# The value bias folded into the output bias, and half of the head copies given to ScalarE

### What is the reference?

```python
q = (query @ Wq + bq).reshape(B, T, H, Dk)
k = (key @ Wk + bk).reshape(B, S, H, Dk)
v = (value @ Wv + bv).reshape(B, S, H, Dv)
scores = jnp.einsum('bthd,bshd->bhts', q / sqrt(Dk), k) + causal_mask
attn = jax.nn.softmax(scores, axis=-1)
ctx = jnp.einsum('bhts,bshd->bthd', attn, v).reshape(B, T, H * Dv)
out = ctx @ Wo + bo
x = _layernorm(x + out)
```

### What does the change do?

The value bias is no longer added in the copy of the heads. Once, behind the first mixer pass, TensorE multiplies it, broadcast over the rows, with the output weights (eight matmuls into `pvb`), and VectorE adds the product to the row of the output bias. The copy of an even half is now done by ScalarE, behind both sets of exponentials of its step and ahead of the tanh and copies for the experts; VectorE keeps the copy of an odd half, at the same place and size. Each half has a semaphore of its own. Some one-time semaphores are merged.

```diff
@@ TensorE
             def b_pv(b, p):
                 if half:
-                    pe.wait_ge(sem["headsT_sb"], upto("headsT_sb", b, p - 1))
+                    pe.wait_ge(sem["headsT0_sb"], upto("headsT0_sb", b, q))
...
             def b_wo(b, q):
-                if q == 0 and not later(b):
-                    pe.wait_ge(sem["wo_in"], 16)
-                pe.wait_ge(sem["headsT_sb"], upto("headsT_sb", b, 2 * q + 1))
+                pe.wait_ge(sem["headsT0_sb"], upto("headsT0_sb", b, q))
+                pe.wait_ge(sem["headsT1_sb"], upto("headsT1_sb", b, q))
...
+            def b_bias():
+
+                pe.wait_ge(sem["wo_in"], 16)
+                for j in range(NCH):
+                    ins = mm(pvb[:, 0:P], c_(f"bv{j}").to_broadcast([P, P]), wo[:, j, :], start=(j == 0), stop=(j == NCH - 1))
+                ins.then_inc(sem["bo_bank"], 1)
...
+                if A and not later(a):
+                    b_bias()
@@ ScalarE
+            def b_heads_T(b, p):
+
+                act.wait_ge(sem["pv"], upto("pv", b, p))
+                if p > 1:
+                    act.wait_ge(sem["wo"], upto("wo", b, p // 2 - 1))
+                elif later(b):
+                    act.wait_ge(sem["wo"], whole("wo", b - 1))
+                f(hT[:, 0:4, :], seqs(pvb[:]), ACT.Copy).then_inc(sem["headsT0_sb"], 1)
...
                         b_probs(b, s, 1)
                     if B and s == 0:
                         b_project(b, 20, 21)
+                    if B and s >= LAG and s % 2 == 0:
+                        b_heads_T(b, s - LAG)
                     if up_in(d, s - 1) is not None:
                         d_y(up_in(d, s - 1))
@@ VectorE
             def b_heads_T(b, p):
 
-                half = p % 2
...
-                V.tensor_tensor(hT[:, 4 * half:4 * half + 4, :], seqs(pvb[:]),
-                                c_(f"bv{4 * half}", 4).unsqueeze(2).to_broadcast([P, 4, T]),
-                                ALU.add).then_inc(sem["headsT_sb"], 1)
+                V.tensor_copy(hT[:, 4:8, :], seqs(pvb[:])).then_inc(sem["headsT1_sb"], 1)
+
+            def b_bias():
+                dve.wait_ge(sem["bo_bank"], 1)
+                V.tensor_tensor(brow["bo"], brow["bo"], pvb[:, 0:P], ALU.add).then_inc(sem["bo_all"], 1)
...
-                    if B and s >= LAG:
+                    if B and s > LAG and odd:
                         b_heads_T(b, s - LAG)
...
+                if A and not later(a):
+                    b_bias()
@@ GpSimd
             def a_x1_bo(a):
                 pool.wait_ge(sem["ln1_out"], whole("ln1_out", a))
+                if not later(a):
+                    pool.wait_ge(sem["bo_all"], 1)
```

### What did one profiled run look like?

One profiled execution on the slowest core, in us unless ns is written; L12 is line 12 of the kernel. 1 busy time (PEld: TensorE's weight loads), 2 busy tenths in 40 slices (PEclk: granted clock), 3 DMA queues, 4 the chain that ended last, 5 costly groups with the idle time before them and its releaser, 6 DMA issues. The chain is left out here.

```text
span 1583.6 us, 34587 instructions
## 1 busy us (share of the span) xinstructions
PE 1337.1 (84%) x11280; PEld 1088.3 (69%) x11280; DVE 1031.6 (65%) x2744; ACT 881.8 (56%) x3267; POOL 831.9 (53%) x988
## 2 busy tenths in 40 slices
PE   2879797989899998989888898989889899887552
PEld 1667676777777776777777776767777777776452
DVE  3566657565756767667776767766776767677335
ACT  3665555565665665565665655565655656454121
POOL 4343435553456545664566545564576545567244
PEclk9999899999999999999999999999999999999677
DMA  7000000032112212133122222123122222134573
GB/s 211 8 7 8 7 8 13 11 90 84 34 60 69 84 53 64 46 102 90 36 63 75 80 64 65 44 87 93 32 71 70 89 71 65 31 106 140 156 207 87
DMA packets 149426, 110.00 MB, mean 69 GB/s; under 512 B 12736, under 2 KB 144384, under 8 KB 149248
## 3 DMA queue, kind: packets, MB, share of 16 engines
q1 hardware_dynamic: 139328, 89.43, 19.3%
q0 software_dynamic: 8192, 16.79, 3.7%
q10 hardware_dynamic: 1728, 1.57, 0.3%
HBM read 73.14 MB, written 34.60 MB: 68 GB/s over the span
## 5 line engine op out<-in xcount | busy, mean ns | idle before, releaser
L1801 POOL TENSOR_TENSOR pr<-pr,ri 128x480 f32<-128x480 f32 x256 | 250.3, 992 | 269.9 <-DVE ri L1402 268.1
L1067 ACT ACTIVATE pr<-sE,nm 128x120 f32<-128x120 f32 x512 | 177.6, 359 | 298.3 <-DVE nm L1388 288.4
L702 PE MATMUL pvb<-pT,vv 120*64 120x128 f32 x2048 | 143.1, 283 | 44.7 <-DVE pT L1398 44.4
L1067 ACT ACTIVATE pr<-sO,nm 128x120 f32<-128x120 f32 x512 | 178.8, 381 | 0.0
L669 PEld LDWEIGHTS sE<-kT,qT 64*128 64x128 f32 x1024 | 127.9, 193 | 54.9 <-issue 54.9
L702 PEld LDWEIGHTS pvb<-pT,vv 120*64 120x64 f32 x2048 | 112.5, 139 | 74.2 <-DVE pT L1398 56.8
L1830 POOL DMA_INDIRECT sorted_x<-x,slot x128 | 128.4, 1003 | 49.1 <-issue 34.5
L669 PE MATMUL sE<-kT,qT 64*128 64x120 f32 x1024 | 151.8, 290 | 0.0
L669 PE MATMUL sO<-kT,qT 64*128 64x120 f32 x1024 | 151.8, 290 | 0.0
L528 PE MATMUL t<-ident_f,pr 128*120 128x128 f32 x1024 | 146.5, 290 | 1.1 <-POOL pr L1801 1.0
L711 PE MATMUL pvb<-wo,hT 128*128 128x128 f32 x1024 | 133.6, 285 | 13.3 <-DVE hT L1412 13.3
(11 more groups left out here) (383 smaller groups left out, 3601.7 us busy)
## 6 DMA issues: line engine op xcount, KB each, us to landing
wq<-in_w_e SPq DMA_DIRECT2D x232, 128.0 KB, 2.4
sorted_y<-yq SPq DMA_DIRECT2D x68, 256.0 KB, 2.5
xq<-sorted_x SPq DMA_DIRECT2D x58, 256.0 KB, 2.8
xt<-in_x SPq DMA_DIRECT2D x16, 256.0 KB, 3.0
sorted_x<-yq SPq DMA_DIRECT2D x16, 256.0 KB, 4.1
cT<-in_ctxT SPq DMA_DIRECT2D x16, 240.0 KB, 3.0
out_y<-y SPq DMA_DIRECT2D x48, 64.0 KB, 1.6
sorted_x<-x,slot POOLq DMA_INDIRECT x128, 2.3
```

What stands on the lines that cost most here:

```text
L702: ins = mm(pvb[r * DK:(r + 1) * DK, (k // 2) * T:(k // 2 + 1) * T], vv[:, q, h * DK:(h + 1) * DK], pT[:, 4 * r + k // 2, :], start=True, s ...
L1067: ins = f(pr[:, p % RING, r, i, :], score_banks[r][:, i * S:(i + 1) * S], ACT.Exp, bias=nm[:, p % 2, r, i:i + 1], accum_out=rsum[:, p % 2, ...
L1801: GP.tensor_tensor(pr[:, p % RING, r, :, :], pr[:, p % RING, r, :, :], ri[:, p % 2, r, :, :].to_broadcast([P, 4, S]), ALU.mult).then_inc(s ...
```

### How long did it take before?

| | before |
|---|---|
| median of 3 runs | 1586.12 us (1582.41 to 1586.73) |
| the profiled execution: its own time, its span | 1585.28 us, 1583.6 us |
| mean granted TensorE clock | 0.952 |
| TensorE (PE) busy | 1337.1 us, 84% |
| VectorE (DVE) busy | 1031.6 us, 65% |
| ScalarE (ACT) busy | 881.8 us, 56% |
| GpSimd (POOL) busy | 831.9 us, 53% |
| copy of the heads on VectorE, L1412 | 128 times, 87.7 us, 685 ns each |
| exponentials on ScalarE, L1067, the activations alone | 1024 times, 356.4 us |

### What was predicted before the run?

TensorE was taken as nearly the limit, waiting for a ring of ScalarE and VectorE. Steps 2 and 4 (20 us), step 8 (11) and bias (2) made 33 us, half counted: 16 us slower, 1602 us, range 1582 to 1620.

### What happened to the run time?

The kernel now needs 1.8% more time.

| | before | after |
|---|---|---|
| median of all runs | 1583.85 us (10 runs) | 1609.58 us (9 runs) |
| ratio, 95% interval | | 1.0176 [1.0154, 1.0198] |
| the profiled execution's span | 1583.6 us | 1606.8 us |
| mean granted TensorE clock | 0.952 | 0.958 |
| TensorE busy | 1337.1 us | 1339.2 us |

The kernel is 1.8% slower, by 25.7 us. VectorE lost 40 us of work and ScalarE gained 29 us, at nearly the same work and mean clock of TensorE. The time is in new waiting.

A forecast was written before the change was run, and what follows sets the result against it.

The forecast's parts named there:

- the sum of 16 us: Whole kernel: of 33 us of added delay half was counted, 16 us slower.
- the halving: Only half of the 33 us counted, since TensorE waits in only 65 places for some 128 steps.
- Taking the copy off VectorE uncovers idle time: Even steps: reciprocals behind VectorE's copy wait for exponentials anyway (1.19 us idle), so removing the copy moves little.
- The strongest way to the other side: VectorE's 0.69 us relief reaches 16 or more of 33 TensorE waits; about 1576 us; faster by over 0.3%: 0.16.
- Each copy delays the ring by up to 0.63 us: Steps 2 and 4: ScalarE's copy delays VectorE's next copy and maxima by up to 0.63 us, 20 us in all.
- Half of it is absorbed, as TensorE is late in the odd steps: Half of the 33 us counts, as TensorE waits in only 65 places and is late in odd steps.
- Step 6 was priced at nothing: The prediction gave terms for steps 2, 4 and 8 and none for step 6.
- Step 8 costs 0.7 us per group, 11 us: Step 8: ScalarE waits for the value product, then copies before freeing the key product's bank; 0.7 us per group, 11 us.
- The bias product costs 2 us once at most: The bias product costs 2 us at most, once in the kernel.

### Why was the prediction right, and where its sum was off?

**The main cause.** The attention of a group of four sequences runs in steps, and VectorE's maxima of a step, ScalarE's exponentials, and TensorE's scores for the next step form a ring. In steps 2 and 4 of each group ScalarE's copy of the heads stands behind the exponentials and ahead of what VectorE needs next: in step 2 the experts' tanh and the row sums of the mixer's norm, in step 4 the experts' tanh. VectorE copies the probabilities and takes the next maxima only behind these. Each copy pushes the next maxima back by 0.49 us, at full clock: the stretch behind step 2 grew from 5.74 to 6.23 us and that behind step 4 from 6.35 to 6.85 us, together 14.9 us over 16 groups. With ScalarE copying in these two steps only, the kernel took 1603.46 us beside 1584.83 (ratio 1.0125 [1.0103, 1.0146]); with ScalarE copying in the two other steps only, 1585.67 us (1.0010 [0.9996, 1.0023]). With all four copies moved to the end of their steps, behind those tanh and sums, on ScalarE still, it took 1585.34 us beside 1584.20 (1.0001 [0.9984, 1.0017]). So the loss is the place of the instruction in ScalarE's order, not the work. The copies of these two steps make 18.6 of the 25.7 us, and 14.9 us are seen in the two stretches behind them; the rest is told below.

**Forecast: slower, 1602 us, 1582 to 1620.** Measured 1609.58 us beside 1583.85, a ratio of 1.0176 [1.0154, 1.0198]. Direction and range held; the sum of 16 us was short of the 25.7 us. That it came this near is in part luck: two of its terms were too large, the halving was without ground, and about 7 us are of a kind that it did not have.

**"Taking the copy off VectorE uncovers idle time."** Right. The reciprocals behind VectorE's copy wait for the exponentials: the first one 0.28 us before and 1.05 us after, the second one 1.19 and 1.20 us. With the even copies left out on both engines the kernel took 1583.64 us beside 1584.20 (1.0008 [0.9992, 1.0024]). The strongest way to the other side, 16 of TensorE's waits for VectorE shortened by 0.69 us, did not happen. VectorE was busy 65% of the time and TensorE waited 44.4 us for it, and still the copy did not count, as behind it VectorE waited for ScalarE. In the Trainium skill, "Perfetto Trace Analysis", section Optimizing Scalar/DVE Operations, it says that "if DVE is saturated, offloading some work to Scalar (or even GPSIMD) may make sense". VectorE, the DVE of that page, was not saturated here at 65%, and the offload gained nothing.

**"Each copy delays the ring by up to 0.63 us."** The mechanism was right, the term mis-sized: 0.63 us was the length of such a copy in the trace, but what it adds to ScalarE's order is the distance from its start to the next start, 0.48 us (copy at 793.41, tanh at 793.89). In the Trainium skill, "ScalarE: Activation LUTs", section What ACT_TABLE_LOAD costs, activations that follow one another are said to overlap by about 93 ns; here the copy of 0.64 us overlaps its follower by 0.16 us, and the trace decides.

**"Half of it is absorbed, as TensorE is late in the odd steps."** This step failed. Steps 2 and 4 were priced at 20 us and halved to 10; they cost 14.9 us, at 0.49 us per step in nearly every group from the sixth on, with nothing absorbed. A count of TensorE's waits over the span (65 places in 128 steps) said nothing of these steps: TensorE can be behind in the value products and the ring of scores, maxima and exponentials still sets when the next maxima start. TensorE's wait for VectorE's probability copy grew from 44.4 us in 33 places to 55.5 us in 42.

**Step 6 was priced at nothing, without a reason.** That was nearly right. VectorE comes to its tanh 0.5 us later there too, but in the groups with a lower clock its maxima wait for TensorE's scores anyway (1.36 us before, 1.22 us after, in the same group). In groups of the later part at full clock the stretch behind step 6 had 5.87 to 5.92 us with VectorE's copy and 6.03 to 6.05 us with ScalarE's, some 0.15 us more (one group, with 6.84 us under either, is left aside).

**"Step 8 costs 0.7 us per group, 11 us."** Right in kind, too large: the stretch behind step 7 grew by 5.1 us in all, about 0.34 us per group, and the sum itself differs by up to 2 us between kernels with VectorE's copy there. The term counted ScalarE's later release of a bank and left out that TensorE already waited close behind it: 13.2 us of waiting for VectorE's key copy became 13.2 us of waiting for ScalarE's. ScalarE's own 45.8 us of new waiting for the value product mostly fell into time in which it would have been idle. In the time of the whole kernel, step 8 is not clear: with VectorE copying there and ScalarE in steps 2, 4 and 6 the kernel had 1.0125 [1.0090, 1.0161], against 1.0176 [1.0154, 1.0198] with all four.

**"The bias product costs 2 us once at most."** Nothing speaks against it: with the fold alone the kernel took 1584.07 us beside 1584.20 (1.0006 [0.9991, 1.0021]), and the first maxima started 1.0 us later.

**What the prediction left out, and what stays open.** Some 7 us (25.7 less 18.6) appear only when the copies of steps 6 and 8 come on top of those of steps 2 and 4; by themselves these two cost 0.8 us, within noise. Part of this may be TensorE's clock behind step 6. That stretch has two usual lengths, near 5.9 us at a granted clock of 1.00 and near 7.3 us at 0.77, with a few of 8.3 us near 0.6. Among ten groups of the later part, four had full clock before and none after. It was four with ScalarE's copies in steps 2 and 4 alone, five with those in 6 and 8 alone, two with those in 2, 4 and 6, and four or five in the kernels without any ahead of the tanh. One link can be read from the traces: with the copies in steps 2 and 4 TensorE's wait for the probability copy, just ahead of this stretch, is longer, in every second group 2.1 instead of 1.7 us. In all eight kernels together, none of the 17 such stretches behind a wait of 2.0 us or more had full clock, and 29 of the 63 behind a shorter one had it. But the five others of the changed kernel had a wait of only 1.5 us and no full clock either, where four of the five did with copies in steps 2 and 4 alone. With one profile of each this is an observation, and the cause of the 7 us stays open. So does that of the some 4 us by which the 18.6 us are more than the 14.9 us of the two stretches; they stand in no one stretch.

### What carries over to other kernels?

Before moving work from one engine to another, read on the giving engine what ends its next wait, and on the taking engine who waits for the instructions right behind the new place. A copy that frees a buffer needed only a few microseconds later belongs behind everything that another engine waits for at once, as it did here at the end of the step. Price an instruction on an engine in order by the distance between starts, and do not discount it by a count of another engine's waits over the whole span.

### What did the runs show of the hardware?

- ScalarE starts its next instruction before the record of the last one ends: after a 128x512 copy out of PSUM of 0.64 us the next began 0.48 us after the copy's start, and what waited on ScalarE behind it moved by 0.49 to 0.50 us.
- The same 128x512 copy out of PSUM is as long on VectorE as the sum with a broadcast column that it replaced (0.69 us both), so folding the bias away saved no VectorE time by itself.
- TensorE's granted clock behind step 6 was 1.00 in some groups and 0.77 or about 0.6 on average in others of the same execution, mixtures of its two levels of 2.4 and 1.2 GHz. The same instructions then took 7.3 or 8.3 us instead of 5.9. Just ahead of this stretch the engine stood still for the probability copy, and once within it for the scan, mostly for 1.4 us. Behind 2.0 us or more of the first wait none of 17 stretches had full clock; behind 1.1 to 1.7 us 29 of 63 had it, so the same idle time stood ahead of both clocks. In the Trainium skill, "TensorE: Matmul & The Clock Gate", section What's actually happening, the clock is full or half, by how busy this engine has been recently; that fits the 17, and no row here tells what decided among the 63.
